# The seventh block product of nine 1024 x 1024 stages is split once more into seven products of 256 columns

### Which function is being tuned?

```python
def _L0_attn_ref(x, w_in, b_in, a, b, w_out, b_out):
    h = jnp.einsum('btd,ed->bte', x, w_in) + b_in
    A = jax.nn.sigmoid(a)
    def step(state, h_t):
        state = A * state + b * h_t
        return (state, state)
    _, ys = jax.lax.scan(step, init, jnp.swapaxes(h, 0, 1))
    y = jnp.swapaxes(ys, 0, 1)
    return jnp.einsum('btd,ed->bte', y, w_out) + b_out

def _L0_ffn_ref(x, weight, aux_weight1, aux_weight2, bias):
    h = jnp.einsum('btc,cd->btd', x, weight)
    h = jnp.einsum('btc,cd->btd', h, aux_weight1)
    h = jnp.einsum('btc,cd->btd', h, aux_weight2)
    return jnp.tanh(h + bias)

# x: (16, 4096, 1024) f32; sa, ca, ga, sb, cb, gb = silu(c) @ wmod, ga and gb clamped away from 0
h = _layernorm(x) * (1 + ca) + sa
x = x + ga * _L0_attn_ref(h, ...)
h = _layernorm(x) * (1 + cb) + sb
x = x + gb * _L0_ffn_ref(h, ...)
```

### What was edited?

In nine stages (INNER: n = 7, 9, 10, 12, 13, 15, 16, 18 and 19; five output projections and four ffn products) the seventh quadrant product, o = 6, is itself done by the seven-product scheme, on 256 x 256 quadrants. Its seven inner blocks have 12 matmuls of 256 columns each, two output halves side by side in one bank. Four of the inner blocks are a new operand slot o = 7, placed between the blocks of o = 5, three are o = 6. The operand sums of the inner level are new VectorE instructions (`inner_sum`), the finished inner blocks are added with `part` in place of `evict(n, EV11)`, and the inner weights are computed once per weight matrix in stages 3 and 6 (`iprep_*`) and stored to DRAM. In an output-projection stage of these nine, `apply` of the next layernorm moves behind and between the additions of banks. A matmul carries the first-write flag only at the first of a bank's two halves.

```diff
+IPREP_G = (2, 1, 0)[:2]
+IPREP = dict(zip((6, 9), range(1, len(IPREP_G))))
+INNER = [n for n in range(6, NG - 4) if SEQ[n][0] in (2, 3) and n not in IPREP
...
+IW = (0, 2, 1)
...
+PIECES = [[0, 1, 2, 3, 4, 7, 5, 6] if n in INNER else list(range(7)) for n in range(NG)]
+PQ = [(n, o) for n in range(NG) for o in PIECES[n]]
+
+
+def blocks(n):
+    b = [(o, m) for o in range(5) for m in range(4)]
+    if n in INNER:
+        return b + [(7, 0), (7, 1), (5, 0), (7, 2), (5, 1), (7, 3), (5, 2), (5, 3),
+                    (6, 0), (6, 1), (6, 2)]
+    return b + [(o, m) for o in (5, 6) for m in range(4)]
...
+MM, SPL, EVB = {}, {}, [0]
+for _n in range(NG):
+    for _b in blocks(_n):
+        MM[(_n,) + _b] = 64 + len(MM) + 1
+    for _o in PIECES[_n]:
+        for _j in range(2 if _n in INNER and _o >= 6 else 1):
+            SPL[_n, _o, _j] = len(SPL) + 1
+    EVB.append(EVB[-1] + (15 if _n in INNER else 12))
...
+def free_cnt(q):
+    n, o = PQ[q]
+    return MM[n, o, 2 if n in INNER and o == 6 else 3]
...
+        def quad_c(n):
+            return src_of(n)[:, (SWAP if SEQ[n][0] == 2 else range(4))[2]]
+
+        def inner_src(n, o, j):
+            X = quad_c(n)
+            if (o, j) == (7, 1):
+                return TTI
+            if (o, j) == (6, 1):
+                return X[:, 0:2, 0:256].unsqueeze(1)
+            h = 0 if o == 7 else 2
+            return X[:, h:h + 2].rearrange("p k (s c) -> p s k c", s=2)
+
+        def inner_dst(q, o, j, h):
+            a, b = (2 * j, 2 * j + 2) if (o, j) != (6, 1) else (2, 3)
+            return OI[:, q % 3, a:b, h]
...
+                    if n == 3 and o == 3:
+                        inner_load(0)
+                    if n == 3 and o == 6:
+                        inner_store(0)
+                    if n in IPREP and o == 0:
+                        inner_load(IPREP[n])
+                    if n in IPREP and o == 4:
+                        inner_store(IPREP[n])
...
+            def inner_block(bank, q, w, s, first):
+                for h in range(2):
+                    ps = W[bank][:, 256 * h:256 * h + 256]
+                    c = slice(128 * h, 128 * h + 128)
+                    for kk in range(2):
+                        te.matmul(ps, WI[:, q % 3, w, 0, kk, c], OI[:, q % 3, s, 0, kk],
+                                  start=(first and h == 0 and kk == 0), stop=False,
+                                  skip_group_check=True)
+                        te.matmul(ps, WI[:, q % 3, w, 0, kk, c], OI[:, q % 3, s, 1, kk],
+                                  start=False, stop=False, skip_group_check=True)
+                    for kk in range(2):
+                        mm = te.matmul(ps, WI[:, q % 3, w, 1, kk, c], OI[:, q % 3, s, 0, kk],
+                                       start=False, stop=(kk == 1), skip_group_check=True)
+                mm.then_inc(s_mm, 1)
...
+                for o, m in blocks(n):
+                    q = PQ.index((n, o))
+                    if m == 0:
+                        te.wait_ge(s_lo, split_cnt(n, o))
+                        te.wait_ge(s_wl[q % 3], 16 * (q // 3 + 1))
+                    if n in INNER and o == 7:
+                        if m == 0:
+                            te.wait_ge(s_ev, ev_cnt(n, EV12, 0))
+                        elif m == 1:
+                            te.wait_ge(s_ev, ev_cnt(n, EV12, 1))
+                        elif m == 2:
+                            te.wait_ge(s_ev, part_cnt(n, 0))
+                        else:
+                            te.wait_ge(s_ev, part_cnt(n, 2))
+                        inner_block((0, 1, 0, 0)[m], q, (0, 2, 3, 1)[m], (0, 2, 3, 1)[m], m < 2)
+                    elif n in INNER and o == 6:
+                        if m == 0:
+                            te.wait_ge(s_ev, ev_cnt(n, EV12, 2))
+                        elif m == 1:
+                            te.wait_ge(s_ev, part_cnt(n, 1))
+                        else:
+                            te.wait_ge(s_ev, part_cnt(n, 3))
+                        inner_block((2, 1, 0)[m], q, IW[m], m, m == 0)
+                    else:
...
             def lo(n, o):
-                q = 7 * n + o
-                ve.wait_ge(s_hi, q + 1)
+                q = PQ.index((n, o))
+                if n in INNER and o >= 6:
+                    for j in range(2):
+                        ve.wait_ge(s_hi, SPL[n, o, j])
+                        ve.tensor_tensor(inner_dst(q, o, j, 1), inner_src(n, o, j),
+                                         inner_dst(q, o, j, 0), ALU.subtract).then_inc(s_lo, 1)
+                        if (o, j) == (7, 1):
+                            inner_sum(n, 3)
+                    return
+                ve.wait_ge(s_hi, split_cnt(n, o))
                 ve.tensor_tensor(OR[:, q % 3, 1], t_src(n, o), OR[:, q % 3, 0],
                                  ALU.subtract).then_inc(s_lo, 1)
+
+            def inner_sum(n, i):
+                X = quad_c(n)
+                b11, b12 = X[:, 0:2, 0:256], X[:, 0:2, 256:512]
+                b21, b22 = X[:, 2:4, 0:256], X[:, 2:4, 256:512]
+                if i == 0:
+                    ve.wait_ge(s_t, t_cnt(n, 3))
+                    if n - 1 in IPREP:
+                        ve.wait_ge(s_ib, 32 * IPREP[n - 1] + 32)
+                    op = ve.tensor_tensor(TTI[:, 0], b12, b11, ALU.subtract)
+                elif i == 1:
+                    ve.wait_ge(s_t, t_cnt(n, 4))
+                    op = ve.tensor_tensor(b12, b22, b12, ALU.subtract)
+                elif i == 2:
+                    ve.wait_ge(s_t, t_cnt(n, 5))
+                    op = ve.tensor_tensor(TTI[:, 1], b12, b11, ALU.add)
+                else:
+                    ve.wait_ge(s_t, t_cnt(n, 6))
+                    ve.wait_ge(s_lo, SPL[n, 7, 0])
+                    op = ve.tensor_tensor(b11, b21, TTI[:, 1], ALU.subtract)
+                op.then_inc(s_t, 1)
+
+            def part(n, j):
+
+                t, k = SEQ[n]
+                o, m, bank, mh, nh, last = ((7, 0, 0, 0, 0, False), (7, 1, 1, 1, 1, False),
+                                            (7, 2, 0, 0, 1, False), (7, 3, 0, 1, 1, True),
+                                            (6, 0, 2, 0, 0, True), (6, 1, 1, 0, 1, True),
+                                            (6, 2, 0, 1, 0, True))[j]
+                q = RES_Q[3]
+                if j == 0:
+                    ve.wait_ge(s_cp, cp_cnt(n, CP1, 3))
+                if j == 3 and t == 2:
+                    ve.wait_ge(s_oac[q], 16 * k)
+                ve.wait_ge(s_mm, mm_cnt(n, o, m))
+                if last and j < 6:
+                    ve.wait_ge(s_ev, part_cnt(n, (1, 0, 2)[j - 3]))
+                ms, c = slice(2 * mh, 2 * mh + 2), slice(256 * nh, 256 * nh + 256)
+                ps = W[bank][:].rearrange("p (h c) -> p h c", h=2)
+                sv = SV[:, 0, ms, c]
+                dst = sv
+                if last:
+                    dst = (src_of(n)[:, G3_PLACE[3], ms, c] if t == 3
+                           else (YB if t == 1 else x2_of(k))[:, q, ms, c])
+                if t == 3:
+                    op = ve.tensor_tensor(dst, ps, sv, ALU.add)
+                else:
+                    for h in range(2):
+                        op = ve.scalar_tensor_tensor(dst[:, h], ps[:, h],
+                                                     res_scale(n, 3, 2 * mh + h)[0], sv[:, h],
+                                                     ALU.mult, ALU.add)
+                op.then_inc(s_ev, 1)
...
+            def iprep_s(i):
+                a11, a21 = XR[:, 0:2, 0:256], XR[:, 0:2, 256:512]
+                a22 = XR[:, 2:4, 256:512]
+                ve.wait_ge(s_iw, 16 * i + 16)
+                ve.tensor_tensor(TTI[:, 0], a21, a22, ALU.add).then_inc(s_is, 1)
+                ve.wait_ge(s_is, 4 * i + 1)
+                ve.tensor_tensor(a21, a11, a21, ALU.subtract).then_inc(s_is, 1)
+                ve.tensor_tensor(TTI[:, 1], TTI[:, 0], a11, ALU.subtract).then_inc(s_is, 1)
...
-                if lp is not None and n > 1:
+                if lp is not None and n > 1 and n not in INNER:
                     apply(lp, 0)
 
                 lo(n, 4)
-                if lp is not None:
+                if n in IPREP:
+                    iprep_lo_b(IPREP[n])
+                if n in INNER:
+                    for i in range(3):
+                        inner_sum(n, i)
+                if n in INNER and lp is not None:
+                    apply(lp, 0)
+                elif lp is not None:
                     if n == 1:
                         apply(lp, 0)
                     apply(lp, 1)
...
+                if n in INNER:
+                    lo(n, 7)
+                    if lp is not None:
+                        apply(lp, 1)
                 lo(n, 5)
...
+                if n == 3:
+                    iprep_s(0)
                 if n > 1:
                     evict(n, EV22)
+                if n == 3:
+                    iprep_lo_a(0)
                 if n in ADJ and n:
```

(116 more changed lines are left out.)

130 lines of the change are left out of this document (107 added, 23 removed).

### Where does the old version spend its time?

How to read it: one execution, slowest core, us unless ns; L and a number is a source line. 1 busy time by engine, 2 the same in 40 slices (tenths; PEclk the granted TensorE clock), 3 DMA queues, 4 the chain that set the end, 5 groups by cost and what they waited for, 6 DMA issues and landing times.

```text
span 1977.3 us, 27433 instructions; the slowest of 8 cores (1967.6 to 1977.3 us)
## 1 busy us (share of the span) xinstructions
PE 1953.1 (99%) x9856; PEld 886.6 (45%) x9856; DVE 1529.6 (77%) x1161; ACT 1209.3 (61%) x1397; POOL 91.2 (5%) x138
## 2 busy tenths in 40 slices
PE   7999989999999999999999999999999999999998
PEld 3444434444444444444444444444444444444444
DVE  4639877988588967898688948897788958888873
ACT  5746655447755776558754686458755775435484
POOL 0000000000000000000000000000000000000000
PEclk9999989999999999999999999999999999999999
DMA  9997997965786567764875568665885568626567
GB/s 274 327 312 240 286 336 229 288 234 204 191 228 214 198 187 216 223 246 152 214 204 219 213 179 215 220 238 164 207 230 205 210 175 216 212 107 173 210 163 178
DMA packets 64404, 431.98 MB, mean 218 GB/s; under 512 B 7680, under 2 KB 7920, under 8 KB 15376
## 3 DMA queue, kind: packets, MB, share of 16 engines
q1 hardware_dynamic: 46368, 330.47, 48.7%
q0 software_dynamic: 17616, 98.70, 22.2%
q10 hardware_dynamic: 288, 1.06, 0.2%
HBM read 340.94 MB, written 89.26 MB: 218 GB/s over the span
## 4 chain that ended last, share of the span: by engine, by line
PE 92%; DMA 5%; DVE 1%; ACT 1%; issue 1%; SPq 0%; ACTq 0%; DVEq 0%
PE z L612 17%; PE z L614 17%; PE z L617 17%; PE w L612 13%; PE w L617 13%; PE w L614 13%; DMA SQ<-xt 2%; DMA XA<-wint 2%; PE w L630 1%; DMA SV<-a1t 1%; PE w L680 0%; ACT OR L1286 0%; PE z L630 0%; DVE OR L808 0%; ACT SQ L1372 0%
## 5 line engine op out<-in xcount | busy, mean ns | idle before, releaser
L612 PE MATMUL z<-OR,WR 128*128 128x512 bf16 x1632 | 619.7, 380 | 4.9 <-DVE OR L808 4.5
L614 PE MATMUL z<-OR,WR 128*128 128x512 bf16 x1632 | 619.5, 380 | 0.0
L612 PE MATMUL w<-OR,WR 128*128 128x512 bf16 x1280 | 485.9, 380 | 2.3 <-DMA WR<-ws_d 2.3
L614 PE MATMUL w<-OR,WR 128*128 128x512 bf16 x1280 | 485.8, 379 | 0.0
L617 PE MATMUL z<-OR,WR 128*128 128x512 bf16 x1632 | 419.3, 379 | 0.0
L617 PE MATMUL w<-OR,WR 128*128 128x512 bf16 x1280 | 329.2, 380 | 0.0
L612 PEld LDWEIGHTS z<-OR,WR 128*128 128x128 bf16 x1632 | 159.8, 98 | 200.9 <-issue 11.7
L617 PEld LDWEIGHTS z<-OR,WR 128*128 128x128 bf16 x1632 | 159.9, 98 | 193.2 <-issue 1.1
L614 PEld LDWEIGHTS z<-OR,WR 128*128 128x128 bf16 x1632 | 159.8, 98 | 189.9 <-issue 0.8
L808 DVE TENSOR_TENSOR OR<-YB,OR 128x2048 bf16<-128x2048 f32 x48 | 110.0, 2291 | 116.7 <-ACT OR L1286 116.4
L612 PEld LDWEIGHTS w<-OR,WR 128*128 128x128 bf16 x1280 | 125.2, 98 | 155.9 <-issue 8.0
(11 more groups left out here) (186 smaller groups left out, 2035.4 us busy)
## 6 DMA issues: line engine op xcount, KB each, us to landing
WR<-ws_d SPq DMA_DIRECT2D x168, 1024.0 KB, 6.7
XA<-x SPq DMA_DIRECT2D x32, 1024.0 KB, 14.8
SQ<-xt SPq DMA_DIRECT2D x28, 1024.0 KB, 6.8
out<-XC SPq DMA_DIRECT2D x28, 1024.0 KB, 11.4
out<-XC POOLq DMA_DIRECT2D x28, 1024.0 KB, 11.9
XC<-x POOLq DMA_DIRECT2D x21, 1024.0 KB, 10.0
SS<-mr_d POOLq DMA_DIRECT2D x14, 1024.0 KB, 6.3
XR<-wmod POOLq DMA_DIRECT2D x20, 512.0 KB, 12.0
```

The lines of the kernel that those rows point to most:

```text
L612: te.matmul(ps[:], WR[:, wslot, 0, kk, c], OR[:, oslot, 0, kk, :], start=(first and kk == 0), stop=False, skip_group_check=True)
L614: te.matmul(ps[:], WR[:, wslot, 0, kk, c], OR[:, oslot, 1, kk, :], start=False, stop=False, skip_group_check=True)
```

### What were the times without the change?

| what | value |
|---|---|
| median of 3 runs | 1981.6 us (1980.4 to 2325.26) |
| the profiled execution: its time | 1979.14 us |
| its span, slowest core (8 cores) | 1977.3 us (1967.6 to 1977.3) |
| granted TensorE clock, all cores | 0.997 to 1.000 |
| matmuls / weight loads | 9856 / 9856 |
| VectorE, ScalarE busy | 1529.6 us (77%), 1209.3 us (61%) |
| matmul of 512 columns, mean time of one in the profile | 380 ns |
| PE waits named by the trace, whole span | 11.3 + 4.5 + 2.3 + 0.6 + 0.2 + 0.2 us |

### What was expected?

The prediction took TensorE to bound the kernel: 1981.6 us, less 11.7 us for nine changed stages, plus 2.5 us for small waits, gave 1972.4 us, 8 times in 10 between 1967 and 1985 us.

### Did it help?

The kernel now needs 4.0% more time.

| | before | after |
|---|---|---|
| median | 1981.6 us (5 runs beside it) | 2063.34 us (5 runs) |
| ratio, 95% interval | 1 | 1.0404 (1.0384 to 1.0425) |
| span of the slowest core in the profile | 1977.3 us | 2057.3 us |
| granted TensorE clock, by core | 0.997 to 1.000 | 0.980 to 0.984 |
| PE waits named by the trace | 19.1 us | 90.9 us |

The kernel became 4% slower, where I had predicted 1972.4 us, with a range that ended at 1985 us. The page of the kernel after shows the same lines as the earlier trace rows: TensorE's busy time is unchanged, 80 us of span have been added, and its share of the chain has fallen from 92% to 76%.

A forecast was written before the change was run, and what follows sets the result against it.

The forecast's parts named there:

- TensorE bounds the kernel: Whole kernel: TensorE is busy 99% of the span, 92% of the chain; only its work or a new wait moves the end.
- the short matmuls pace by their columns: Inner blocks: a 256-column matmul costs 0.108 us, seven blocks 9.07 us against 10.36 us dropped, saving 1.29 us per changed stage.
- The weight loads: Ahead of each short matmul: a load takes 98 ns, just under 108 ns, so expected to stay hidden with little room.
- the strongest way to be slower: Changed stages: 756 short matmuls at 0.14 us take 105.8 us against 93.3 us; kernel 1994 us; over 2% slower had 0.03.
- another 4 us of waiting in every changed stage: TensorE, beyond the 1994 us case: the extra waiting said to be needed for slower by over 2%, chance 0.03.
- the first inner block would find its bank free: Stage 10: product 4's first addition, needed at 1002.6 us, ran at 1003.25 us before; expected some 2 us early.
- make up for this: VectorE, stage 10: applies moving back offset the earlier need for product 4's first addition, expected some 2 us early.
- VectorE's 15 to 18 us of free time: Stages 9 and 10: VectorE has 15.1 and 18.6 us free, set against its added work.
- 2.5 us for small waits in all: Whole kernel: allowance for all small waits, added to the forecast time.
- an estimate of 7 to 8 us: VectorE, per changed stage: added work from four operand sums, about 2 us more splitting, and additions in pieces.
- the operand ring frees its slots no later than needed: Operand rings: slots become free no later than they are needed; no separate size given.
- the weights' preparation: Stages 3 and 6: preparing inner weights adds VectorE work and loads once; no separate size, 2.5 us allowed for all small waits.

### Why was the prediction wrong?

**That TensorE bounds the kernel, and only its own work or a new wait moves the end: right.** Its busy time is 1953.1 us before and 1952.4 us after. Its named waits rose from 19.1 to 90.9 us, 71.8 us of the 80.0 us by which the span grew.

**That the short matmuls pace by their columns, 0.108 us each and 9.07 us for the seven inner blocks: right.** TensorE's timeline in stage 10 after the change; the three lines at L763 are the starts of three groups of six 256-column matmuls:

```profile
1030.88 0.27 PE L763 MATMUL w<-OR,WR 128*128 128x256 bf16 x1
...
1031.53 0.27 PE L763 MATMUL w<-OR,WR 128*128 128x256 bf16 x1
...
1032.18 0.27 PE L763 MATMUL w<-OR,WR 128*128 128x256 bf16 x1
```

Six of them take 0.655 us, 0.109 us each, so a changed stage saves 10.36 - 9.17 = 1.19 us and nine save 10.7 us. The weight loads stayed hidden, and the price of 0.14 us for a short matmul in the strongest way to be slower, which came from no row, is answered by 0.109 us. The sum there of another 4 us of waiting in every changed stage was wrong too: from 1994 us it takes 3.0 us in each of nine to be over 2% slower. The Trainium skill's page "TensorE: Matmul & The Clock Gate", section "Back-to-back issue gap", gives N / 2.4 + 2.5 ns for the isolated gap between two matmuls of N columns at full clock, which is 109 ns for 256 columns, and the trace agrees. The same section gives about 131 ns as the sustained spacing at 512 columns; here 336 of them took 72.50 us, 216 ns each, and the measurement decides.

**That the first inner block would find its bank free: right.** The first addition of product 4 ran at 1027.69 us and the first inner matmul at 1030.88 us, 3 us later. One reading was off: before the change this addition (1003.25 us) stood behind a split that had waited 2.29 us for ScalarE, not behind an apply, which had ended 7 us earlier, ahead of the additions of product 3.

**That the moved applies "make up for this", with VectorE's 15 to 18 us of free time in these stages, and 2.5 us for small waits in all: this is the step that failed.** I compared VectorE's new work with its free time within the stage, and did not follow what comes behind the applies in its order. The amount of new work was about right: 6.8 us a changed stage (189.0 us in place of 175.3 us in a period with two of them), against an estimate of 7 to 8 us. The work that bears on TensorE is a series across the border of two stages: fourth apply of the output projection, layernorm sums of the finished chunk, residual addition, three more rounds of sums, and then the statistics matmuls of the next stage. The fourth apply must stand ahead of the first sums, because it reads the buffer (SS) that they write. Before the change this series ended at 1046.6 us, 23.3 us into the next stage, and TensorE wanted it at 26.0 us: 2.7 us of slack. The change put the fourth apply behind the additions of the last inner blocks, which can't run before TensorE has done those blocks, and behind the split of the next stage's product 1. The series then ended 39.2 us into the next stage, 15.9 us later. The traces divide it:

- 4.6 us are the two instructions of the fourth apply. In the run in which only its affine part was moved, and TensorE had no other long pause in a period, the sums came 9.46 us late; with the apply itself one place ahead they came 4.85 us late.
- 3.8 us are a wait of the second instruction of the sums for a square on ScalarE, which stood there behind the late apply's affine part (1066.42 us).
- The rest, 7.5 us, is not from the applies. The operand sum and the split of the next stage's product 1 stand behind the additions of the inner blocks too; this split stood 7.4 us ahead of the next stage before the change and 4.2 us behind its beginning after it. It stood at the same 4.2 us with the applies in their old places and with each one place ahead, and the sums, which follow it, were 4.86 and 4.85 us late. No run moved this split, so this last part is read from the traces and not shown by a change.

**The main cause of the measured outcome is this series on VectorE, late by the order of work in the five changed output projections.** TensorE paid for it twice in each of five periods of three stages: 8.0 us at the second product of the next stage, where ScalarE's copy of a bank stood in its queue behind the affine part of the late apply, and 2.6 to 3.1 us at the statistics matmuls. What shows it:

- With the inner products in the output projections alone the kernel took 2066.7 us, as slow as the whole change; with them in the ffn stages alone 2007.9 us, and the 8 us waits were gone.
- With only the affine part of the fourth apply moved behind the bank copies, the 8 us wait went, and the wait for the sums grew from 3 to 9.46 us, 2046.6 us in all: ScalarE's queue chose where TensorE waits, and some 15 us of how long; VectorE's series chose that it waits.
- With the statistics broadcast earlier and each apply one place ahead, and all the arithmetic kept, the kernel took 2018 to 2020 us. The 8 us wait was gone and the one for the sums 4.85 us.
- With the applies simply put back in their old places the kernel took 2078.0 us: they then held up the additions of product 4, and the first inner block waited 11 us in the four output projections that follow an ffn stage with inner products (2.1 us in the fifth), and the sums were 4.86 us late all the same. With the broadcast as late as it was, the move was needed, and its price came one stage later.

VectorE and ScalarE work through their instructions in the order given: ScalarE stood idle for 7.08 us for its affine part with a finished bank waiting to be copied. The Trainium skill's page "Perfetto Trace Analysis", section "Tensor Engine Instruction (MATMUL, LD_WEIGHTS)", says the same of both, that they are strictly first in, first out, and the trace agrees.

**That the operand ring frees its slots no later than needed: right for TensorE, and blind to a second effect.** The ring has three slots, and with an eighth operand per stage the split of the next stage's product 0 waits for an inner block (in stage 9 ScalarE waited 1.46 us for one). In ffn stage 9 the split of the next stage's product 1 came 1.6 us behind the stage's end, where before it came 7.5 us ahead of it; how much of this is the ring and how much the work ahead of it on ScalarE and VectorE, no run separates. The variance stands behind it, and so the broadcast of the statistics was issued at 1000.43 us, 21.9 us into the next stage, in place of 12.7 us. With the inner products in the ffn stages alone the slowest core had three waits of 3.8 to 5.7 us from this, and three of the eight cores had none. In the whole change it cost little: VectorE waited 0.4 us for the broadcast in stage 10.

**That the weights' preparation is a small part of 2.5 us: wrong in size.** With the preparation alone and no inner products the kernel was 0.74% (0.55 to 0.92%) slower, about 15 us. VectorE stood 12.6 us for a weight load in stage 3, in front of additions that TensorE needed, and TensorE then had waits of 3.2, 2.2 and 5.2 us.

**The ledger.** One period of three stages took 218.7 us before and 231.8 us after, 13.1 us more. Named waits add 8.0 + 3.0 + 0.3 + 0.3 us, two inner stages save 2.4 us, and 3.9 us are left over; they lie behind the pauses, where matmuls of 512 columns start 0.43 us apart in place of 0.22. The granted clock gives the same: 0.50 over 4.1 us behind the long pause and 0.60 over 4.2 us behind the short one are 2.1 + 1.7 us. Five periods are 66 us and the preparation 15 us, 81 us against 80 us of span. What the prediction saw, 10.7 us less for TensorE, is real, and even in the best arrangement that was run it stayed below what the preparation and the late sums cost.

### What carries over to other kernels?

An engine with free time in a stage can still be the limit: what counts is its series from the last thing that must come first to the first thing that another engine waits for, and in a kernel of repeated stages that series often ends in the stage behind. Before moving work back "because there is room", look for the next reader of what stands behind it, write down how early that reader was served before (here 2.7 us), and treat any instruction that waits for the busiest engine's last block as a fence for all that is queued behind it. When a wait moves to another instruction as one queue is reordered, as 8.0 us for a copy became 9.5 us for the sums, the cause is further up, in the queue that both depend on.

### What did the runs show of the hardware?

In this kernel a pause of TensorE of some microseconds cost more than its length. Behind the 8.0 us pause the granted clock was 0.50 from 1068.9 to 1073.0 us, 1.2 GHz, with matmuls of 512 columns 0.43 us apart. Behind a pause of 3.0 us, at 1089.78 us, it was 0.82 as the mean of the stretch from 1092 to 1097 us:

```profile
1092.00:1097.00 5.00, 5.00 (x21) 2.06 (x20) 4.89 (x4) 0.00 (x0) 0.00 (x0) 0.82 0.00 0
```

With the broadcast earlier and each apply one place ahead, the clock was 0.50 from 1073.2 to 1078.0 us, behind a pause of 4.85 us. In the kernel before, it was at full speed from 293 us to the end of the work. I had not put a price on this; here it is about 4 us in a period with 11.6 us of waits.
